# Graph network kernel: leaky rectifier of the edge network split between ScalarE and VectorE, one of four wide one-hots made by ScalarE

**Profile.** One profiled execution on the slowest core, in us unless ns is written; L12 is line 12 of the kernel. 1 busy time (PEld: TensorE's weight loads), 2 busy tenths in 40 slices (PEclk: granted clock), 3 DMA queues, 4 the chain that ended last, 5 costly groups with the idle time before them and its releaser, 6 DMA issues.

```text
span 1002.6 us, 26156 instructions
## 1 busy us (share of the span) xinstructions
PE 889.7 (89%) x8897; PEld 716.7 (71%) x8897; DVE 732.5 (73%) x2599; ACT 258.1 (26%) x757; POOL 728.2 (73%) x746
## 2 busy tenths in 40 slices
PE   6789797989997989979898999879999989998896
PEld 4567585768776777858676887767887868776675
DVE  5776867686875778675878687686868886866765
ACT  3221321222231313231222222222212231222214
POOL 3777777776777777777777677777777777777760
PEclk9879999979999999998999999998999999999998
DMA  7332332322232323232232243232323223222221
GB/s 172 78 78 68 75 77 70 85 63 72 62 78 67 84 67 81 68 76 68 75 84 69 73 118 81 68 79 67 74 65 82 70 76 81 59 75 67 69 53 37
DMA packets 118443, 75.43 MB, mean 75 GB/s; under 512 B 78165, under 2 KB 105941, under 8 KB 118309
## 3 DMA queue, kind: packets, MB, share of 16 engines
q0 software_dynamic: 23488, 48.15, 18.3%
q1 hardware_dynamic: 91333, 24.26, 10.6%
q10 hardware_dynamic: 3488, 1.31, 0.5%
HBM read 69.97 MB, written 2.44 MB: 72 GB/s over the span
## 4 chain that ended last, share of the span: by engine, by line
PE 59%; POOL 12%; DVE 12%; issue 10%; DMA 4%; DVEq 1%; ACT 1%; POOLq 0%; SPq 0%
PE ps L979 15%; PE ps L897 14%; POOL xg L601 12%; PE ps L912 11%; PE ps L919 6%; PE ps L885 6%; PE ps L963 4%; DVE oh_key L1242 3%; PE ps L893 3%; DVE A L1215 2%; DMA xg<-xt_table,idx 2%; DVE msg L1198 1%; ACT fin_sq L730 1%; PE ps L861 1%; DMA w1n_sb<-W1n_two 1%
## 5 line engine op out<-in xcount | busy, mean ns | idle before, releaser
L601 POOL DMA_INDIRECT xg<-xt_table,idx x734 | 722.1, 984 | 243.6 <-issue 208.7
L712 ACT ACTIVATE hT<-ps,cols 128x256 f32<-128x256 f32 x202 | 95.6, 473 | 636.0 <-PE ps L885 631.9
L1242 DVE TENSOR_SCALAR oh_key<-iota_k,keyf 128x500 bf16<-128x500 f16 x808 | 245.5, 365 | 1.2 <-ACT keyf L696 1.2
L897 PE MATMUL ps<-w2e_bd,hT 128*128 128x128 f32 x1616 | 243.9, 296 | 0.0
L897 PEld LDWEIGHTS ps<-w2e_bd,hT 128*128 128x128 f32 x1616 | 204.3, 199 | 26.0 <-issue 2.0
L912 PE MATMUL ps<-oh_key,xg 128*128 128x500 bf16 x736 | 190.7, 382 | 1.0 <-DVE A L1257 1.0
L1257 DVE TENSOR_TENSOR A<-ps,A 128x500 f32 x202 | 136.2, 674 | 69.3 <-PE ps L912 67.1
L979 PE MATMUL ps<-A 128*128 128x192 bf16 x1800 | 169.1, 254 | 8.3 <-DVE A L1215 8.2
L979 PEld LDWEIGHTS ps<-A 128*128 128x128 bf16 x1800 | 155.8, 101 | 26.1 <-DVE A L1215 15.0
L919 PEld LDWEIGHTS ps<-oh_rel,msg 128*65 128x65 f32 x1616 | 126.6, 145 | 20.7 <-DVE msg L1198 20.5
L919 PE MATMUL ps<-oh_rel,msg 128*65 128x20 f32 x1616 | 126.3, 214 | 16.9 <-DVE msg L1198 16.8
(11 more groups left out here) (109 smaller groups left out, 411.8 us busy)
## 6 DMA issues: line engine op xcount, KB each, us to landing
ea<-ea_t SPq DMA_DIRECT2D x202, 64.0 KB
xg<-xt_table,idx POOLq DMA_INDIRECT x734
A<-src_rows SPq DMA_DIRECT2D x18, 256.0 KB
idx<-src_cols SPq DMA_DIRECT2D x202, 2.0 KB
xt_table<-ident_h ACTq DMA_DIRECT2D x1, 800.0 KB, 11.0
xt_table<-xt_sb SPq DMA_DIRECT2D x6, 128.0 KB, 2.0
A<-A SPq DMA_DIRECT2D x2, 384.0 KB
out<-acc SPq DMA_DIRECT2D x5, 128.0 KB
```

Of the source, the lines that this page charges most:

```text
L601: nc.gpsimd.indirect_dma_start(out=rows[:, j, k, :], out_offset=None, in_=table[:, :], in_offset=bass.IndirectOffsetOnAxis(ap=index[:, j, ...
L712: nc.scalar.activation(hT[:, s, 0, :, :], z, ACT.Relu, bias=b1e_up[:, 0:1], scale=1.0 - SLOPE)
L897: mm = nc.tensor.matmul(ps_e[sl][:, a * P:(a + 1) * P], hT[:, sl, part, a, :], w2e_bd[:, :], start=False, stop=(a == 1 and part == 1))
L1242: nc.vector.tensor_scalar(oh_key[:, sl, k, :], iota_k[:, 0:KEYS], kf[:, KEY, k:k + 1], None, ALU.is_equal)
```

**Starting point.**

| | before |
|---|---|
| median of 3 runs | 1013.08 us (1008.29 to 1014.81) |
| profiled execution, its own time | 1004.45 us |
| span of its trace | 1002.6 us |
| TensorE matmul busy | 889.7 us, 89% |
| TensorE weight load busy | 716.7 us, 71% |
| VectorE busy | 732.5 us, 73% |
| GpSimd busy | 728.2 us, 73% |
| ScalarE busy | 258.1 us, 26% |
| mean granted TensorE clock | 0.956 |
| chain of waits, by engine | PE 59%, POOL 12%, DVE 12%, issue 10%, DMA 4% |

**Computes.**

```python
# layer 0: messages weighted by an edge network
x_t  = leaky_relu(x @ W1n + b1n, 0.1) @ W2n + b2n
e_t  = leaky_relu(edge_attr @ W1e + b1e, 0.1) @ W2e + b2e        # 103125 x 32 -> 64 -> 64
msgs = x_t[src] * e_t * dp_scale
out0 = layernorm(x + segment_sum(msgs, dst) * res_w) * gamma + beta
x    = layernorm(x + out0)
# layer 1: mean of the neighbours, then a linear layer
h_N  = segment_sum(x[src], dst) / max(segment_sum(1, dst), 1)
out  = layernorm(x + concat(x, h_N) @ W.T + b)
```

**Patch.**

- Leaky rectifier of the edge network. Before, ScalarE wrote two parts, Relu(0.9(z+b)) and 0.1(z+b), and TensorE multiplied both by `w2e_bd` and added them in PSUM (four matmuls a group). After, ScalarE writes 0.1(z+b) alone, VectorE makes max(z+b, 0.1(z+b)) from PSUM and that tile, and TensorE does two matmuls a group.
- The fourth of the four wide one-hots of a group leaves VectorE; ScalarE makes it as Relu(1 - |iota - key|), by two activations.
- In VectorE's step the sums are added (`add_sums`) and the rectifier of group g+2 is done before the near work; the counts are added at the step's end as before. In TensorE's step `hidden(g+2)` stands before `edge_rows(g+1)`.
- In the setup there are eight warming matmuls instead of four, and four more after the first two matmuls of the node network.

```diff
-WARM = 4
+WARM = 8
+KEEP = 4
...
+            def distance(g, s):
+                act.wait_ge(keyf_ready, g + 1)
+                k = KEY * TILES + TILES - 1
+                nc.scalar.activation(away[:, s, :], iota_k[:, 0:KEYS], ACT.Abs, bias=keyf[:, s, k:k + 1], scale=-1.0).then_inc(away_made, 1)
+            def last_hot(g, s):
+                act.wait_ge(away_made, g + 1)
+                wait_from(act, a_done, g - 1)
+                nc.scalar.activation(oh_key[:, s, TILES - 1, :], away[:, s, :], ACT.Relu, bias=one_col[:, 0:1], scale=-1.0).then_inc(last_hot_done, 1)
...
-            def leaky(g, s):
+            def sloped(g, s):
                 act.wait_ge(h_done, g + 1)
                 wait_from(act, et_done, g - 1)
-                z = ps_h[s].rearrange("p (a e) -> p a e", a=2)
-                nc.scalar.activation(hT[:, s, 0, :, :], z, ACT.Relu, bias=b1e_up[:, 0:1], scale=1.0 - SLOPE)
-                nc.scalar.activation(hT[:, s, 1, :, :], z, ACT.Identity, bias=b1e_lo[:, 0:1],
-                                     scale=SLOPE).then_inc(leaky_done, 1)
+                nc.scalar.activation(hT[:, s, :, :], hidden_of(s), ACT.Identity, bias=b1e_lo[:, 0:1], scale=SLOPE).then_inc(sloped_done, 1)
...
                     if exists(g + SLOTS):
                         copy_keys(g + SLOTS, j % SLOTS)
-                        leaky(g + SLOTS, j % SLOTS)
+                        distance(g + SLOTS, j % SLOTS)
+                        sloped(g + SLOTS, j % SLOTS)
+                        last_hot(g + SLOTS, j % SLOTS)
...
             node_hidden(0)
             node_hidden(1)
+            warm(KEEP)
             pe.wait_ge(second_loaded, 16)
...
                 for a in range(2):
-                    for part in range(2):
-                        mm = nc.tensor.matmul(ps_e[sl][:, a * P:(a + 1) * P], hT[:, sl, part, a, :], w2e_bd[:, :],
-                                              start=False, stop=(a == 1 and part == 1))
+                    mm = nc.tensor.matmul(ps_e[sl][:, a * P:(a + 1) * P], hT[:, sl, a, :], w2e_bd[:, :], start=False, stop=(a == 1))
...
             def adjacency(g, j, turn):
                 sl = j % SLOTS
                 pe.wait_ge(oh_done, g + 1)
+                pe.wait_ge(last_hot_done, g + 1)
...
+                    if exists(g + 2):
+                        hidden(g + 2, (j + 2) % RING, turn + (j + 2) // RING)
                     if exists(g + 1):
                         edge_rows(g + 1, nx, True)
-                    if exists(g + 2):
-                        hidden(g + 2, (j + 2) % RING, turn + (j + 2) // RING)
...
+            def leaky(g, s):
+                dve.wait_ge(sloped_done, g + 1)
+                h = hT[:, s, :, :]
+                nc.vector.scalar_tensor_tensor(out=h, in0=hidden_of(s), scalar=b1e_sb[:, 0:1], in1=h, op0=ALU.add, op1=ALU.max).then_inc(leaky_done, 1)
+
+            for g in range(SLOTS):
+                leaky(g, g)
...
-                for k in range(TILES):
+                for k in range(TILES - 1):
                     nc.vector.tensor_scalar(oh_key[:, sl, k, :], iota_k[:, 0:KEYS], kf[:, KEY, k:k + 1], None, ALU.is_equal)
...
+                    base = dve.value_load(base_i[0:1, bass.ds(g, 1)], min_val=0, max_val=N - 1)
+                    if not last_of(g):
+                        add_sums(g, j % SLOTS, base)
+                    if exists(g + SLOTS):
+                        leaky(g + SLOTS, j % SLOTS)
...
-                    add_windows(g, j % SLOTS)
+                    add_counts(g, base)
+                    if last_of(g):
+                        add_sums(g, j % SLOTS, base)
```

More of the change, by code:

```diff
@@ L151, in gnn_kernel @@
         cols = sb("cols", [P, 64])
-        b1e_sb, b1e_up, b1e_lo, scl, eps_sb, zero_col, unused = (cols[:, i:i + 1] for i in range(7))
+        b1e_sb, one_col, b1e_lo, scl, eps_sb, zero_col, unused = (cols[:, i:i + 1] for i in range(7))
         rw_bc = cols[:, 8:10]
@@ L229, in gnn_kernel @@
         ea = lb("ea", [P, RING, P])
-        hT = lb("hT", [P, SLOTS, 2, 2, P])
+        hT = lb("hT", [P, SLOTS, 2, P])
         xg = lb("xg", [P, RING, TILES, ROW])
@@ L234, in gnn_kernel @@
         oh_rel = lb("oh_rel", [P, SLOTS, TILES, SPAN])
+        away = lb("away", [P, SLOTS, KEYS], F16)
         loop.close()
@@ L283, in gnn_kernel @@
         h_done = sem("h_done")
+        sloped_done = sem("sloped_done")
         leaky_done = sem("leaky_done")
@@ L287, in gnn_kernel @@
         oh_done = sem("oh_done")
+        away_made = sem("away_made")
+        last_hot_done = sem("last_hot_done")
         a_done = sem("a_done")
@@ L454, in row_of, with hidden_of @@
             return v.rearrange("(a d) -> a d", a=1).to_broadcast([P, n])
+        def hidden_of(s):
+            return ps_h[s].rearrange("p (a e) -> p a e", a=2)
         def natural(table):
@@ L761, in node_stages @@
                 part_two(n)
-            act.wait_ge(bias_ready, 3)
+            act.wait_ge(bias_ready, 2)
             for g in range(SLOTS):
-                leaky(g, g)
+                sloped(g, g)
             act.wait_ge(flag_made, 1)
@@ L770, in _ @@
                     copy_keys(g, g)
+                act.wait_ge(iotas, 1)
+                for g in range(SLOTS):
+                    distance(g, g)
+                    last_hot(g, g)
                 act.wait_ge(table_written, 16 * CH)
@@ L844, in _, with warm @@
             ones = msg[:, :, :, :].rearrange("p s k c -> p (s k c)")
-            for _ in range(WARM):
-                nc.tensor.matmul(ps[:, 7, 0:2 * P], ones[:, 0:P], ones[:, 0:2 * P], start=True, stop=True)
+            def warm(count):
+                for _ in range(count):
+                    nc.tensor.matmul(ps[:, 7, 0:2 * P], ones[:, 0:P], ones[:, 0:2 * P], start=True, stop=True)
+            warm(WARM)
             def node_hidden(c):
@@ L876, in _ @@
             pe.wait_ge(zeroed, 1)
-            pe.wait_ge(bias_ready, 4)
+            pe.wait_ge(bias_ready, 3)
             def hidden(g, j, turn):
@@ L1092, in _ @@
             nc.vector.memset(zero_col[:, :], 0.0)
+            nc.vector.memset(one_col[:, :], 1.0)
             nc.vector.memset(msg[:, :, :, :], 1.0)
@@ L1143, in _ @@
             nc.vector.tensor_scalar(b1e_lo[:, :], b1e_sb[:, :], SLOPE, None, ALU.mult).then_inc(bias_ready, 1)
-            nc.vector.tensor_scalar(b1e_up[:, :], b1e_sb[:, :], 1.0 - SLOPE, None, ALU.mult).then_inc(bias_ready, 1)
             dve.wait_ge(idents, 2)
@@ L1257, in add_counts @@
                 nc.vector.tensor_tensor(win, ps_a.rearrange("p (b s) -> p b s", s=SPAN), win, ALU.add).then_inc(a_added, 1)
[L1259 to L1266, removed]
             def g_window_sums(layer, g, sl):
```

**Forecast.** The prediction took GpSimd's gathers to pace the loop: 4 us of waits and 2 us of shorter gathers off, nothing given back, about 1007 us from a median of 1013. It predicted 1006 us, range 994 to 1018.

**Effect.** New time over old: 1.0101, so slower.

The change made the kernel slower by 1%: median 1024.25 us (1016.85 to 1025.76, 13 runs) against 1013.08 us (1006.51 to 1017.86, 13 runs), ratio 1.0101 with a 95% interval of 1.0073 to 1.0129. The forecast was 1006 us, in a range of 994 to 1018.

The account below looks back on a forecast made before the run.

Parts of the forecast that it names:

- GpSimd's gathers pace the loop: GpSimd's gathers set the loop's pace, running 951 us of the 1002.6 us span, nearly all idle time being 0.30 us gaps.
- about 4 us of waits could be won: GpSimd's gathers: of 20.0 us waiting on TensorE and VectorE, only about 4 us could be won by faster engines.
- the gathers will go on at their own rate: GpSimd's gathers keep their own rate, while TensorE waits for gathered rows more often.
- the one-hots' term: Fewer wide one-hots on VectorE may shorten a few slower gathers (mean 984 ns, usual 940), worth perhaps 2 us.
- The path named for a slower time: VectorE stalls ahead of its masks, counts and ring slots come late, gathers stall 0.1 us a group: about 1030 us.
- TensorE's removed work is worth 122 us of busy time: Edge network's second layer on TensorE: halved matmuls save about 122 of 243.9 us, 0.6 us a group.
- VectorE would be busy some 23 us more: VectorE loses a one-hot (about 61 us) and gains a rectifier (84 us): some 23 us more, on an engine 73% busy.
- The setup: Warming matmuls ahead of the loop may move the first gather by 1 us either way.

**Why the prediction was wrong.**

**The main cause.** The change is slower because its new order of VectorE's step, with the sums added ahead of the masks, changes when VectorE's masks run against GpSimd's gathers, and more of the gathers that meet masks are held, each by up to 0.93 us (1.87 against 0.94). The masks are 450 compares in runs of five, which select table rows for the 18 groups that do without gathers. Held on masks were 15 gathers before and 39 after, though no more gathers met masks (157 and 142). That order alone, put into the kernel before, took 1026.7 us against 1007.9 us (ratio 1.0166, 1.0093 to 1.0239); taken out of the changed kernel it left 1003.1 us (ratio 0.9911). With four masks in five left out, the changed kernel took 984.6 us and the kernel before 986.0 us: the cost of the change was gone.

**That GpSimd's gathers pace the loop: right.** They ran from 21.48 to 972.59 us before and from 23.41 to 992.18 us after, and the 17.7 us that this stretch grew make up most of the 20.6 us between the spans. The chain of waits gave TensorE 59% of the span before; TensorE lost half the matmuls of a layer and the kernel did not gain by it. GpSimd's busy share was only 73%, but almost all of its idle time was the 0.30 us ahead of every gather. (That no removed work stood behind the last gather was nearly so: one of the 202 groups, 1.16 us of matmuls, stood there.)

**That about 4 us of waits could be won: about right in size, but it came only with the sums late again.** GpSimd's waits on TensorE and VectorE fell from 20.0 us over 53 gathers to 12.8 us over 35, with at most some 2 us of that above the regular 0.30 us gaps; the total idle time of the gathers stayed at 229 us. With the sums late again it fell to 223.4 us.

**The step that failed: "the gathers will go on at their own rate".** The prediction took the mean gather of 984 ns as given, or a little lower for fewer one-hots (2 us off). It was 1008 ns: 734 x 24 ns = 17.8 us more where 2 us less was forecast. The sign of the one-hots' term was right by itself, its size was not: with the fourth one-hot back on VectorE the mean gather was 1034 ns and the kernel took 1038.1 us, so giving it to ScalarE saves about 14 us. What was missing is the other group of VectorE operations that the gathers meet, the masks (1.1 us a run). What the gathers took beyond 0.94 us each grew by 12.5 us on masks and by 3.9 us on one-hots, of 17.8. The trace of before had the sign of it: 15 of its 24 gathers of 1.3 us and more stood on masks.

This is the timeline of VectorE and GpSimd after the change (start us, us, engine, line): five masks from 316.76 to 317.85 us, and a gather that begins 0.24 us into them and lasts 1.66 us; it ends 0.81 us after the last mask.

```profile
316.76 1.09 DVE L1249 TENSOR_SCALAR A<-A 128x512 bf16<-128x512 int16 x5
317.00 1.66 POOL L609 DMA_INDIRECT xg<-xt_table,idx  x1 [0.30 <-issue]
```

There were 24 gathers of 1.3 us or more before and 54 after. Counted over the timelines, gathers that begin 0.1 to 0.5 us into a run of masks were 22 before, 12 of them long; 40 after, 28 long; and 14, 8 long, with the sums late again. With the early sums alone in the kernel before, most stood elsewhere: 32 began 0.3 to 0.5 us ahead of a run, 22 of them long. What the traces show of the order is that VectorE then waits for TensorE's sums ahead of the masks (109.7 us in all after; behind the masks, it was 69.2 us before and 24.4 us with the sums late again), so TensorE's sums can set when masks begin. Why that puts the masks where gathers are hurt, and not elsewhere, was not shown.

The held gathers end at fixed distances behind the masks. Of the 39 after the change, 30 began from 0.03 to 0.38 us into a run and ended 0.81 to 0.82 us after it; 9 began 0.1 to 0.45 us ahead of a run and ended 0.12 us after it. The two distances add up to the 0.94 us of an undisturbed gather. So it looks as if a held gather stops 0.12 or 0.82 us into its work, until all five masks are done, and then does the rest; that is an estimate from these rows. In other phases it is VectorE that gives way: gathers that began 0.57 us into a run took 1.02 us, and the run took 1.18 us instead of 1.09.

```profile
402.88 1.18 DVE L1249 TENSOR_SCALAR A<-A 128x512 bf16<-128x512 int16 x5
403.45 1.02 POOL L609 DMA_INDIRECT xg<-xt_table,idx  x1 [0.30 <-issue]
```

On why such operations hold GpSimd, the Trainium skill (SBUF — State Buffer, "Who interferes with whom") states that VectorE and GpSimd share a pair of ports, that some forms of `tensor_scalar` on VectorE use it, that whoever issues first has it for the whole instruction, and that "Issue order, not op shape, decides who blocks"; the same page ("SBUF: two separate sides") says that GpSimd can't write the descriptors of its DMAs while it is locked out. The trace agrees in that either engine can be the one held, by when it starts, but here a hold lasted to the end of a run of five instructions. That the masks are of a form that takes the shared ports was not tested.

**The path named for a slower time: right engine and order, wrong mechanism.** It had VectorE's step stall ahead of the masks, so that counts come late and gathers wait for ring slots, 1030 us. The stall came (109.7 us of waiting for the sums), but the gathers did not wait for slots: their idle time did not grow. They took longer themselves. Slower by over 1% had a chance of 0.10; it came, by a path that was not named.

**That TensorE's removed work is worth 122 us of busy time: too large, and off the path.** The matmuls of the edge network's second layer fell from 243.9 to 154.5 us, by 89 us. Half the matmuls do not take half the time, as a step of the edge groups shows, before and after:

```profile
402.35 1.16 PE L897 MATMUL ps<-w2e_bd,hT 128*128 128x128 f32 x8
404.42 0.71 PE L923 MATMUL ps<-w2e_bd,hT 128*128 128x128 f32 x4
```

That is 0.45 us a group instead of 0.6, or 91 us over 202 groups. The lower granted clock (0.902 of full speed against 0.956) adds little: the mean run of a group was 0.05 us above its commonest length both before and after. The saving does not show in the gathers' stretch.

**That VectorE would be busy some 23 us more: too much, and off the path.** It was 12.3 us more (744.8 against 732.5), though the rectifier took 95.0 us and not 84. It is when VectorE's operations ran that counted, not how long in all.

**The setup: within the 1 us forecast or not, open.** The first gather started 1.9 us later in the trace of the changed kernel; but with the new setup it started at 22.34 to 23.41 us in five traces, and with the old one at 20.65, 21.48 and 28.41 us. No run changed the setup alone.

**The rest of the change helps.** Lighter rectifier on TensorE, one-hot on ScalarE, but sums and rectifier in the old place: ratio 0.9911 (0.9871 to 0.995). The early sums cost about twice what the rest gains. Where that gain of 9 us comes from is only in part known: the gathers' idle time was 5.6 us lower than before (223.4 against 229.0), and no run took out the rectifier alone.

**What to carry to other kernels.**

Find the engine that works without a break by adding its regular gap to its busy time, and then ask what can make its single operation longer, not only what it waits for: an order of work on another engine can do it. When a mean duration of the pacing group is above its commonest one (984 against some 940 ns here), list the long ones with what runs beside them before a change moves that neighbour. Judge reorderings one at a time; here one cost 17 to 19 us and hid a gain of 9.

**What the runs showed of the hardware.**

- An indirect gather issued by GpSimd took 0.94 us alone and up to 1.9 us beside a run of five of VectorE's int16-to-bf16 compares of 128x512. The held ones ended 0.82 us or 0.12 us after the run of masks.
- A hundredth of a microsecond can decide. In the changed kernel 9 gathers that began 0.36 to 0.38 us into a run of masks took 1.52 to 1.54 us, and 9 others that began 0.39 us into it took 0.94 us.
- It goes both ways: where a gather began 0.5 to 0.7 us into the run and took about 1.02 us, the run of masks took 1.12 to 1.28 us instead of 1.09.
- ScalarE's activations of 128x500 in 16 bits, 0.71 us each and 404 of them, lengthened the gathers little if at all: 961 ns with them and few masks, 954 ns without them and few masks.
- Splitting four runs in five of VectorE's masks in two did not keep them from holding gathers: 38 were held against 39.
